# Row maxima of two attentions taken one and a half heads ahead, with the prologues rearranged and the output turned later in the head

## The chip, the cores and the metric

One Trainium2 chip, one core. The metric is the device time of one execution in microseconds (us): the kernel before has a median of 4091.08 us over three runs (4083.86 to 4094.99).

## What is computed

Four layers on a batch of 4 sequences of 1024 tokens of width 256; each layer is an attention-like mixer and a feed-forward part, each with a residual and a layer norm. The change is in the softmax attention of the last two layers only. What the two have in common, cut to the core:

```python
scores = q @ k.T * scale              # per head, 1024 x 1024
scores = where(causal, scores, -inf)
w = softmax(scores, axis=-1)          # exp(s - max(s)) / sum
ctx = w @ v
```

Layer 2's (called a2) has 16 heads of width 16, each with its own keys and values; layer 3's (a3) has 8 heads of width 32 that share one key and value head.

## The kernel before

The kernel handles one batch entry after another (four "batches"): three in a loop and the last one unrolled behind it. In each, both attentions are calls of `attention` (L339). `build` (L1947), `batch` (L2248) and `middle` (L2376) call it. A call is one block in which every engine runs its own list in order, tied to the others by semaphores. Heads are counted n = i * U + u with U = 4; a2 runs heads 0 to 3, then a loop over i, then the last four; a3's two groups of four are both unrolled.

What one head needs, and who does it:

- **Stacks.** ScalarE (`cast_head`, L423) and GpSimd (`stack`, L490) lay the query (and, in a2, the key) out as sums of bf16 terms. TensorE turns a stack into the bank TP in two parts (`turn_part`, L543; in a2 part 0 is K and part 1 is Q, in a3 both are Q), and VectorE copies each part out (`untangle_part`, L777). This is three heads ahead (AHEAD).
- **Maxima.** The row maxima come from coarse scores on their own banks: twelve chunks (L363), for each block of 128 queries one or two chunks of at most 512 keys, by TensorE (`maxima`, L583: L595, and L599 adds the mask on the diagonal) into two banks S1 in turn. VectorE reduces each (L788). A chunk may be written only when the one two before it has been reduced (`mx_taken`, L591). Widths of chunks 0 to 11 in columns: 128, 256, 384, 512, 512, 128, 512, 256, 512, 384, 512, 512; chunks 4, 6, 8 and 10 have no mask. When all twelve are reduced, VectorE splits the maxima into three bf16 terms (`split_maxima`, L792, five small instructions), TensorE turns them into rows 96 to 98 of TP (`turn_maxima`, L603), and ScalarE places them beside the query (`place_maxima`, L735), so that the score matmul subtracts them itself. TP is one bank: before the output is turned into it, the copies and the placed maxima must have left it.
- **Scores.** `scores` (L552) makes the causal score blocks in five segments: four of eight blocks and one of four. After each four blocks it calls `one_chunk` (one maxima chunk), and the head calls it once more behind each segment. ScalarE takes the exponent of a segment (`expo`, L724, L732), GpSimd zeroes above the diagonal (L336).
- **Weighing.** `weigh` (L612, L635) multiplies a segment by the values into the bank O; a head weighs its segments 0 to 2 at its end, and its segments 3 and 4 in the next head's segment 1. VectorE takes O out (`take_out`, L806, L817), TensorE turns it (`turn_out`, L640, L645), VectorE divides by the row sum (`divide`, L819).

The maxima run two heads ahead. TensorE's list for a full head: segment 0 with chunks 0 to 2; segment 1 with 3 and 4, turn the next head's maxima, turn part 0, weigh the former head's last two segments, chunk 5; segment 2 with 6 and 7, turn part 1, chunk 8; segment 3 with 9 and 10, turn the former head's output, chunk 11; segment 4, weigh segments 0 to 2. VectorE's: chunks 0 to 4, copy part 0, take the output out, chunks 5 to 7, copy part 1, chunks 8 and 9, divide, chunks 10 and 11, split.

The prologue of a call makes three heads' stacks and all chunks of heads 0 and 1, with dummy matmuls (`core.busy`, L97, L100) between them: 18 at the start, 16 ahead of heads 1 and 2, 3 after each turned part, 2 after each chunk. In it VectorE also sets rows 96 to 98 of KT to one (L848): four memsets in a2, one in a3.

## Time and profile before

| | |
|---|---|
| median of three runs | 4091.08 us (4083.86 to 4094.99) |
| the profiled execution | 4090.05 us, its span 4088.3 us |
| TensorE matmul / weight load busy | 3628.5 us (89%) / 2735.4 us (67%) |
| VectorE / ScalarE / GpSimd busy | 57% / 48% / 24% |
| reduces of the maxima, L788, in the looped batches | 864, 445.5 us |
| mean granted TensorE clock | 0.969 |

Busy shares are means over stages with different limits. TensorE's matmuls overlap, so that a busy share of it is no measure of its peak. In a timeline row the first number is the start in us from the span's start, the second the time to the end of the merged group, then engine, line, operation, output and input with their shapes and the count; in brackets is the idle time before it and what ended it. A window's row gives the busy time and count of each engine, the granted clock (1.00 is 2.4 GHz), the share of the DMA engines and GB/s.

### The profile page before, as it was taken

How to read it: one execution, taken by the hardware profiler on the slowest of the kernel's cores; microseconds unless marked ns; L12 is line 12 of the kernel's file. 1: busy time of each engine (PE TensorE's matmuls, PEld its weight loads, DVE VectorE, ACT ScalarE, POOL GpSimd, SP SyncE). 2: the span in 40 equal slices, each digit the busy share in tenths (PEclk: the TensorE clock that was granted, in tenths of full speed). 3: DMA queues.
4: the chain of work that ended last, by engine and by line, in shares of the span. 5: the costliest groups of instructions: out<-in, count | busy, mean ns of one | idle time of the engine just before them, and what ended most of it. 6: DMA issues, size and time to landing. Idle time of an engine off the chain costs nothing. (4 is left out here: it accounts for less than half of the span.)

```text
span 4088.3 us, 84716 instructions
## 1 busy us (share of the span) xinstructions
PE 3628.5 (89%) x32526; PEld 2735.4 (67%) x32526; DVE 2350.7 (57%) x5487; ACT 1946.6 (48%) x3116; POOL 983.4 (24%) x1701
## 2 busy tenths in 40 slices
PE   5789998998979998898897999889899799888998
PEld 3468666776657766676665786567676577656776
DVE  6554586655436458665543645856544355585656
ACT  5952356344664336534566432653456642364421
POOL 4502132313210213221321021422232001242212
PEclk7999999998989999999998999999999899999999
DMA  5620000101212000100221200010021120001012
GB/s 186 238 83 32 6 2 4 52 1 55 82 40 85 24 1 2 53 3 1 71 68 48 93 6 1 2 55 1 1 94 50 42 93 6 1 2 45 2 58 95
DMA packets 59505, 182.55 MB, mean 45 GB/s; under 512 B 8534, under 2 KB 10328, under 8 KB 54520
## 3 DMA queue, kind: packets, MB, share of 16 engines
q1 hardware_dynamic: 59128, 177.43, 12.1%
q8 instruction: 248, 4.06, 0.4%
q14 instruction: 129, 1.06, 0.1%
HBM read 148.44 MB, written 28.97 MB: 43 GB/s over the span
## 5 line engine op out<-in xcount | busy, mean ns | idle before, releaser
L788 DVE TENSOR_REDUCE a_MX<-a_S 128x1 f32<-128x512 f32 (+2 forms) x864 | 445.5, 552 | 68.1 <-PE a_S L599 55.6
L732 ACT ACTIVATE a_P<-a_S 128x1024 f32<-128x1024 f32 (+1 forms) x360 | 333.1, 939 | 290.4 <-PE a_S L572 289.9
L1332 ACT ACTIVATE next_a_P<-next_bank 128x1024 f32<-128x1024 f32 (+1 forms) x240 | 225.3, 939 | 238.9 <-PE next_bank L1260 197.9
L595 PE MATMUL a_S<-a_KT,a_QT 96*128 96x512 bf16 (+2 forms) x864 | 284.8, 332 | 42.3 <-DVE a_MX L788 39.7
L572 PE MATMUL a_S<-a_QT,a_KT 99*128 99x128 bf16 (+6 forms) x1680 | 283.2, 276 | 3.8 <-ACT a_P L732 2.6
L2728 POOL TENSOR_TENSOR h_hl<-h_g,h_hh 128x512 fp32r<-128x512 f32 (+1 forms) x102 | 131.1, 1286 | 451.9 <-DVE h_hh L133 451.9
L1339 ACT ACTIVATE next_a_P<-next_a_P 128x1024 f32<-128x1024 f32 (+1 forms) x240 | 231.4, 966 | 0.0
L635 PE MATMUL a_O<-a_P,a_Vh 128*32 128x128 f32 (+1 forms) x5184 | 224.6, 276 | 4.4 <-POOL a_P L336 3.0
L336 POOL TENSOR_SCALAR_AFFINE_SELECT a_P<-a_P 128x128 f32<-128x128 f32 (+2 forms) x360 | 126.3, 363 | 365.2 <-ACT a_P L732 342.8
L1284 PE MATMUL next_bank<-next_a_P,next_a_Vh 128*32 128x128 f32 x3456 | 150.8, 290 | 55.6 <-ACT next_a_P L1339 39.4
L635 PEld LDWEIGHTS a_O<-a_P,a_Vh 128*32 128x32 f32 (+1 forms) x5184 | 182.0, 118 | 24.2 <-issue 11.4
L572 PEld LDWEIGHTS a_S<-a_QT,a_KT 99*128 99x128 bf16 (+1 forms) x1680 | 134.8, 98 | 78.0 <-issue 16.2
L2776 DVE SCALAR_TENSOR_TENSOR h_g<-h_g,h_pg 128x512 f32<-128x512 f32 (+1 forms) x102 | 70.1, 687 | 190.2 <-ACT h_g L2705 189.8
L595 PEld LDWEIGHTS a_S<-a_KT,a_QT 96*128 96x128 bf16 x864 | 83.4, 97 | 140.4 <-DVE a_MX L788 93.2
L100 PE MATMUL a_S<-h_w0qkv 128*128 128x384 f32 x714 | 171.1, 366 | 3.3 <-PEq L210 2.2
L1538 ACT ACTIVATE c_rs<-c_mv,eps 128x1 f32<-128x1 f32 x168 | 49.4, 294 | 245.3 <-DVE c_mv L1502 242.4
L1260 PE MATMUL next_bank<-next_a_QT,next_a_KT 128*128 128x128 bf16 (+2 forms) x864 | 160.1, 282 | 0.0
L1284 PEld LDWEIGHTS next_bank<-next_a_P,next_a_Vh 128*32 128x32 f32 x3456 | 84.0, 112 | 95.2 <-ACT next_a_P L1339 46.8
L1501 DVE BATCH_NORM_STATS2 c_st<-c_ps 128x6 f32<-128x256 f32 x120 | 51.8, 432 | 147.7 <-PE c_ps L1452 147.7
L100 PEld LDWEIGHTS a_S<-h_w0qkv 128*128 128x128 f32 x714 | 120.1, 190 | 10.6 <-issue 4.7
L599 PE MATMUL a_S<-negqb,ident 128*128 128x128 bf16 x576 | 126.9, 220 | 0.0
L1642 POOL TENSOR_TENSOR f1hl<-f_g,f1hh 128x512 fp32r<-128x512 f32 x48 | 62.0, 1291 | 227.7 <-DVE f1hh L133 227.7
(1155 smaller groups left out, 10389.7 us busy)
## 6 DMA issues: line engine op xcount, KB each, us to landing
h_shares<-gates SPq DMA_DIRECT2D x48, 256.0 KB, 4.4
f3uph<-cut_wup_h SPq DMA_DIRECT2D x12, 768.0 KB, 6.3
f3upl<-cut_wup_l SPq DMA_DIRECT2D x12, 768.0 KB, 7.7
f_w0f<-tern_w0f SPq DMA_DIRECT2D x6, 1024.0 KB, 6.2
f3dnh<-cut_wdn_h SPq DMA_DIRECT2D x15, 384.0 KB, 3.3
f3dnl<-cut_wdn_l SPq DMA_DIRECT2D x15, 384.0 KB, 3.9
X<-in_x SPq DMA_DIRECT2D x8, 512.0 KB, 3.6
out_tokens<-X SPq DMA_DIRECT2D x8, 512.0 KB, 2.6
```

The costliest lines, as they stand in the source:

```text
L100: self.nc.tensor.matmul(bank[:, 0:w.shape[2]], w[:, 0, 0:P], w[:, 1, :], start=True, stop=True, skip_group_check=True)
L572: last = nc.tensor.matmul(dst, KT[0:r, u if kper else 0, j, kb * P:(kb + 1) * P], QT[0:r, u, j, qb * P:(qb + w) * P], start=first, stop=en ...
L595: last = nc.tensor.matmul(dst, QT[0:ROWS, u, 0, qb * P:(qb + 1) * P], KT[0:ROWS, u if kper else 0, 0, a * P:e * P], start=True, stop=(e <= ...
L599: last = nc.tensor.matmul(dst[:, (e - a - 1) * P:(e - a) * P], ident[:, :], negq[:, :], start=False, stop=True, skip_group_check=True)
L635: last = nc.tensor.matmul(O[gr * GW:(gr + 1) * GW, sl * P:(sl + 1) * P], v, p, start=(s == 0 and r == 0), stop=True, skip_group_check=True)
L732: nc.scalar.activation(Pb[(u * NS + s) % NPB][:, 0:w], src[:, 0:w], ACT.Exp, scale=50.0 if cap else scale).then_inc(exp_done, 1)
L788: nc.vector.tensor_reduce(MX[:, qb, (a // 4):(a // 4) + 1], S1[(u * NC + ci) % 2][:, 0:(e - a) * P], AX.X, ALU.max).then_inc(mx_taken, 1)
L1260: last = nc.tensor.matmul(dst, self.KT[:, n // 4 % 2, kb * P:(kb + 1) * P], self.QT[:, n % 2, qb * P:(qb + w) * P], start=True, stop=qb != kb,
L1284: last = nc.tensor.matmul(self.O[gr * self.GW:(gr + 1) * self.GW, sl * P:(sl + 1) * P], self.Vh[:, n // 4 % 2, kb, :], self.Pb[g % self.NP ...
L1332: nc.scalar.activation(self.Pb[g % self.NPB][:, 0:w], self.Sp[g % 2][:, 0:w], ACT.Tanh, scale=0.25 / 50.0).then_inc(self.tanh_done, 1)
L1339: nc.scalar.activation(p, p, ACT.Exp, scale=50.0).then_inc(self.exp_done, 1)
L2728: self.nc.gpsimd.tensor_tensor(self.H[1][k % 2][0:r, j, :], self.G[n % self.SLOTS][0:r, :], f32(self.H[0][k % 2][0:r, j, :]), ALU.subtract ...
```

## The change

It sets EARLY = 6. Maxima of a full head n are now chunks 6 to 11 of head n + 1, then chunks 0 to 5 of head n + 2, in the same twelve places of both lists. The split of head n + 1's maxima follows its chunk 11, that is at the sixth place; TensorE turns them after segment 3 (it was after segment 1), and ScalarE places them after segment 3's exponent. The output is turned after two of the three weighings at the head's end, behind the wait for the placed maxima, and VectorE divides last in its list. The wait for the earlier division stands one segment later.

The prologue makes the twelve chunks of head 0 and six of head 1, with one dummy after each; the parts of heads 1 and 2 are turned between them, and the blocks of 16 dummies are gone. The memsets of KT stand at VectorE's start. Head 14 of a2 and head 6 of a3 now have six chunks, and had none.

The diff, cut to its core ("@@" lines name the engine's list and the part):

```diff
+    EARLY = 6
...
+        def ahead_chunks(n):
+
+            return ([(1, x) for x in range(EARLY, NC) if more(n, 1)] + [(2, x) for x in range(EARLY) if more(n, 2)])
...
@@ tensor: prologue
+                def warm_maxima(u, cs):
+                    for x in cs:
+                        maxima(0, u, [x])
+                        core.busy(Sp[1], 1)
...
-                for u in range(AHEAD):
-                    if u:
-                        core.busy(Sp[1], 16)
-                    for x in range(2):
-                        turn_part(0, u, x)
-                        core.busy(Sp[1], 3)
-                    if u == 1:
-                        turn_maxima(0, 0)
-                    for x in range(NC if u < 2 else 0):
-                        maxima(0, u, [x])
-                        core.busy(Sp[1], 2)
+                for x in range(2):
+                    turn_part(0, 0, x)
+                    core.busy(Sp[1], 3)
+                warm_maxima(0, range(0, 4))
+                turn_part(0, 1, 0)
+                warm_maxima(0, range(4, 8))
+                turn_part(0, 1, 1)
+                warm_maxima(0, range(8, NC))
+                turn_part(0, 2, 0)
+                core.busy(Sp[1], 3)
+                turn_maxima(0, 0)
+                warm_maxima(1, range(0, EARLY // 2))
+                turn_part(0, 2, 1)
+                core.busy(Sp[1], 3)
+                warm_maxima(1, range(EARLY // 2, EARLY))
@@ tensor: head
-                    chunk = iter(range(NC))
+                    chunk = iter(ahead_chunks(n))
                     def one_chunk():
-                        c = next(chunk, None)
-                        if kx and more(n, 2) and c is not None:
-                            maxima(*at(i, u, 2), [c])
+                        d, c = next(chunk, (0, None))
+                        if d:
+                            maxima(*at(i, u, d), [c])
                     for s in range(NS):
-                        if s == 0 and late(n, 2):
+                        if s == 1 and late(n, 2):
                             pe.wait_ge(y_done, i * U + u - 1)
                         scores(i, u, s, one_chunk)
                         if kx and s == 2 and more(n, AHEAD):
                             turn_part(*at(i, u, AHEAD), 1)
                         if s == 1:
-                            if kx and more(n, 1):
-                                turn_maxima(*at(i, u, 1))
                             if more(n, AHEAD):
                                 turn_part(*at(i, u, AHEAD), 0)
-                        if s == min(3, NS - 1) and late(n, 1):
-
-                            if more(n, AHEAD):
-                                pe.wait_ge(untangled, tuses(*at(i, u, AHEAD)) + PERG)
-                            if kx and more(n, 1):
-                                pe.wait_ge(m_placed, i * U + u + 2)
-                            turn_out(*before)
+                        if s == 3 and more(n, 1):
+                            turn_maxima(*at(i, u, 1))
                         if s == NS - 1:
-                            for x in range(NS - 2):
+                            weigh(i, u, 0)
+                            weigh(i, u, 1)
+                            if late(n, 1):
+                                if more(n, AHEAD):
+                                    pe.wait_ge(untangled, tuses(*at(i, u, AHEAD)) + PERG)
+                                if more(n, 1):
+                                    pe.wait_ge(m_placed, i * U + u + 2)
+                                turn_out(*before)
+                            for x in range(2, NS - 2):
                                 weigh(i, u, x)
@@ scalar: head
-                        if s == 1 and kx and more(n, 1):
+                        if s == 3 and more(n, 1):
                             place_maxima(*at(i, u, 1))
@@ vector: prologue
+                for x in range(KT.shape[1]):
+                    nc.vector.memset(KT[ROWS:ROWS + 3, x, 0, :], 1.0).then_inc(ones_set, 1)
...
-                for u in range(AHEAD):
-                    untangle_part(0, u, 0)
-                    untangle_part(0, u, 1)
-                    if kx and u < 2:
-                        maxima(0, u, range(NC))
-                        split_maxima(0, u)
-                    if kx and u < 2:
-                        for x in range(u * KT.shape[1] // 2, (u + 1) * KT.shape[1] // 2):
-                            nc.vector.memset(KT[ROWS:ROWS + 3, x, 0, :], 1.0).then_inc(ones_set, 1)
+                untangle_part(0, 0, 0)
+                untangle_part(0, 0, 1)
+                maxima(0, 0, range(0, 4))
+                untangle_part(0, 1, 0)
+                maxima(0, 0, range(4, 8))
+                untangle_part(0, 1, 1)
+                maxima(0, 0, range(8, NC))
+                split_maxima(0, 0)
+                untangle_part(0, 2, 0)
+                maxima(0, 1, range(0, EARLY // 2))
+                untangle_part(0, 2, 1)
+                maxima(0, 1, range(EARLY // 2, EARLY))
...
@@ vector: head
-                    if kx and more(n, 2):
-                        maxima(*at(i, u, 2), range(0, 5))
+                    todo = ahead_chunks(n)
+
+                    def take_maxima(a, e):
+                        for d, x in todo[a:e]:
+                            maxima(*at(i, u, d), [x])
+                            if (d, x) == (1, NC - 1):
+                                split_maxima(*at(i, u, 1))
+
+                    take_maxima(0, 5)
                     if more(n, AHEAD):
                         untangle_part(*at(i, u, AHEAD), 0)
                     if late(n, 1):
                         take_out(*before)
-                    if kx and more(n, 2):
-                        maxima(*at(i, u, 2), range(5, 8))
+                    take_maxima(5, 8)
                     if more(n, AHEAD):
                         untangle_part(*at(i, u, AHEAD), 1)
-                    if kx and more(n, 2):
-                        maxima(*at(i, u, 2), range(8, 10))
-                    if late(n, 1):
+                    take_maxima(8, 10)
+                    if late(n, 1) and EARLY == 0:
                         divide(*before)
-                    if kx and more(n, 2):
-                        maxima(*at(i, u, 2), range(10, NC))
-                    if kx and more(n, 2):
-                        split_maxima(*at(i, u, 2))
+                    take_maxima(10, NC)
+                    if late(n, 1) and EARLY:
+                        divide(*before)
```

## Rows read from the trace of the kernel before

**Rows 1.** windows of a2 and a3: prologue, then heads, batch one
```profile
498.01:532.12 34.11, 31.19 (x212) 24.39 (x213) 21.91 (x45) 5.69 (x18) 12.12 (x29) 1.00 0.01 1
532.12:691.49 159.37, 141.59 (x2082) 93.58 (x2081) 128.03 (x313) 102.79 (x144) 60.86 (x164) 1.00 0.01 2
737.13:772.07 34.94, 33.56 (x234) 26.19 (x235) 20.54 (x44) 5.75 (x12) 10.67 (x17) 1.00 0.00 0
772.07:870.29 98.22, 95.96 (x1137) 73.35 (x1137) 59.33 (x137) 48.31 (x56) 22.24 (x52) 1.00 0.01 2
```

**Rows 2.** waits in full heads of a2: total, times, longest
```profile
PEld a_S L595 <- DVE a_MX L788: 20.3, 39, 0.9
```

**Rows 3.** timeline of TensorE, one a2 head: start, length, engine, line
```profile
561.64 0.39 PE L572 MATMUL a_S<-a_QT,a_KT 99*128 99x512 bf16 x1
...
563.02 0.34 PE L595 MATMUL a_S<-a_KT,a_QT 96*128 96x384 bf16 x1 [0.49 <-DVE a_MX L788]
...
564.38 0.61 PE L608 MATMUL a_TP<-ident,a_MS 128*3 128x128 bf16 x8
564.92 0.65 PE L539 MATMUL a_TP<-ident,a_Ks 128*96 128x128 bf16 x8
...
569.33 0.39 PE L595 MATMUL a_S<-a_KT,a_QT 96*128 96x512 bf16 x1 [0.47 <-DVE a_MX L788]
569.55 0.39 PE L645 MATMUL a_TP<-s_identf,a_OT 128*128 128x128 f32 x2
...
570.40 1.53 PE L635 MATMUL a_O<-a_P,a_Vh 128*32 128x128 f32 x48
571.86 0.39 PE L572 MATMUL a_S<-a_QT,a_KT 99*128 99x512 bf16 x1
```

**Rows 4.** timeline of VectorE, the same a2 head
```profile
562.67 0.62 DVE L788 TENSOR_REDUCE a_MX<-a_S 128x1 f32<-128x128 f32 x2
...
563.45 1.78 DVE L788 TENSOR_REDUCE a_MX<-a_S 128x1 f32<-128x384 f32 x3 [0.16 <-PE a_S L599]
565.61 0.69 DVE L775 COPY a_KT<-a_TP 96x1024 bf16<-96x1024 bf16 x1 [0.37 <-PE a_TP L539]
566.43 0.42 DVE L817 COPY a_OT<-a_O 128x256 f32<-128x256 f32 x1
...
569.98 0.21 DVE L824 RECIPROCAL a_RC<-a_TP 128x8 f32<-128x8 f32 x1 [0.24 <-PE a_TP L645]
...
571.74 0.17 DVE L796 TENSOR_REDUCE a_M<-a_MX 128x8 f32<-128x16 f32 x1
```

**Rows 5.** timeline of TensorE, one a3 head and the next one's start
```profile
796.55 0.61 PE L572 MATMUL a_S<-a_QT,a_KT 99*128 99x512 bf16 x2
...
809.66 0.61 PE L572 MATMUL a_S<-a_QT,a_KT 99*128 99x512 bf16 x2
```

**Rows 6.** groups of VectorE's reduces by shape, a2
```profile
L788 DVE TENSOR_REDUCE a_MX<-a_S 128x1 f32<-128x512 f32 x96 | 63.2, 685 | 1.6 <-PE a_S L595 1.0
...
L788 DVE TENSOR_REDUCE a_MX<-a_S 128x1 f32<-128x128 f32 x32 | 9.2, 286 | 4.7 <-PE a_S L599 4.1 <-DVE a_MS L803 0.2
```

**Rows 7.** timeline of VectorE in a2's prologue
```profile
510.62 2.56 DVE L788 TENSOR_REDUCE a_MX<-a_S 128x1 f32<-128x512 f32 x4 [0.15 <-PE a_S L595]
```

**Rows 8.** timeline of TensorE, first maxima of a2 and of a3
```profile
505.38 0.23 PE L595 MATMUL a_S<-a_KT,a_QT 96*128 96x128 bf16 x1 [0.20 <-DVE a_QT L775]
...
746.33 0.23 PE L595 MATMUL a_S<-a_KT,a_QT 96*128 96x128 bf16 x1 [0.20 <-DVE a_QT L775]
```

**Rows 9.** timeline of GpSimd in a2's prologue
```profile
509.14 0.43 POOL L472 TENSOR_TENSOR a_Qs<-a_RQ,a_Qs 128x128 bf16<-128x128 f32 x1
```

**Rows 10.** timeline of TensorE, start of the last head of a2, of a3
```profile
683.35 1.04 PE L572 MATMUL a_S<-a_QT,a_KT 99*128 99x512 bf16 x5
...
857.55 1.93 PE L572 MATMUL a_S<-a_QT,a_KT 99*128 99x512 bf16 x10
```

**Rows 11.** timeline of ScalarE in the a2 head: maxima placed
```profile
565.22 1.02 ACT L737 ACTIVATE a_QT<-a_TP 3x1024 bf16<-3x1024 bf16 x1
```

More of the change, by code:

```diff
@@ L830, in _ @@
                 copy = lambda o, x: nc.vector.tensor_copy(o, x)
-                if cap:
-                    cast_head(dve, copy, 0, 0, 0)
-                    cast_head(dve, copy, 0, 1, 1)
+                for x in range(KT.shape[1]):
+                    nc.vector.memset(KT[ROWS:ROWS + 3, x, 0, :], 1.0).then_inc(ones_set, 1)
                 if not kper:
@@ L836, in _ @@
                         untangle(KT[:, 0, j, :], j)
-                if cap:
-                    nc.vector.memset(QT[ROWS:P, :, :, :], 0.0).then_inc(ones_set, 1)
-                    nc.vector.memset(KT[ROWS:P, :, :, :], 0.0).then_inc(ones_set, 1)
-                for u in range(AHEAD):
-                    untangle_part(0, u, 0)
-                    untangle_part(0, u, 1)
-                    if kx and u < 2:
-                        maxima(0, u, range(NC))
-                        split_maxima(0, u)
-                    if kx and u < 2:
-                        for x in range(u * KT.shape[1] // 2, (u + 1) * KT.shape[1] // 2):
-                            nc.vector.memset(KT[ROWS:ROWS + 3, x, 0, :], 1.0).then_inc(ones_set, 1)
+                untangle_part(0, 0, 0)
[10 more added lines that the diff above has]
+                maxima(0, 1, range(EARLY // 2, EARLY))
+                if EARLY == NC:
+                    split_maxima(0, 1)
                 def head(i, u, n):
                     before = (i, u - 1) if u else (i - 1, U - 1)
-                    if kx and more(n, 2):
-                        maxima(*at(i, u, 2), range(0, 5))
+                    todo = ahead_chunks(n)
[5 more added lines that the diff above has]
+                    take_maxima(0, 5)
                     if more(n, AHEAD):
```

## Prediction

> **What bounds it now.** I read the windows of the two attentions first, then the waits, then one head of each attention on the engines' timelines. One batch holds an attention a2 of sixteen heads and an attention a3 of eight; the four batches repeat each other to some tenths. In the first batch a2 takes 34.1 us of prologue and 159.4 us of heads, a3 34.9 and 98.2 [rows 1], all at the full granted clock. In a3's heads TensorE is busy 98% of the time: TensorE is the bound, and nothing waits. In a2's heads neither is full (TensorE 141.6 of 159.4, VectorE 128.0), and the waits say why: TensorE's weight loads for the maxima of L595 wait for the reduces of L788 [rows 2]. There are two banks for maxima, so chunk k+2 can be written only when chunk k has been read, and both engines run their lists in order.
>
> One a2 head shows the loop: TensorE starts it at 561.64 and the next at 571.86, 10.22 us; it waits 0.49 before chunk 2 and 0.47 before chunk 10 [rows 3], so it has 9.26 us of work. VectorE waits 0.16, 0.37 and 0.24 [rows 4]: 9.45 us of work. An a3 head runs from 796.55 to 809.66, 13.11 us without a wait [rows 5].
>
> **The hops.** A reduce of 512 columns takes 0.685 us, of 128 0.286 [rows 6]. From the start of a read to TensorE's next write of that bank is 0.35 for 128 columns (562.67 to 563.02) [rows 3, 4], so 0.06 over the duration: 0.74 for 512, 0.35 for 128. From TensorE's start of a 384-column chunk with its mask to the read is 0.43 (563.02 to 563.45); the same 0.43 I take for 512 without a mask, 0.48 with it. A 512 read, a write and the next read thus need 1.17 us; the trace has exactly that case in the prologue, where 0.15 of VectorE idles behind a 256-column read [rows 7].
>
> **Prologue of a2.** Before, first maximum 505.38 [rows 8], first scores 532.12 [rows 1]: 26.74 us, filled with dummy matmuls between 24 chunks. After, 18 chunks with one dummy each. Then VectorE sets the pace: 0.3 to the first read, 5.6 for twelve reduces (0.60 from start to start for 512 columns, six of them; 0.47, 0.33 and 0.20 for two each of 384, 256 and 128), 1.2 for the two copies between them, 1.0 of waits of 0.1 to 0.4 each, 1.2 for splitting the maxima (571.74 and its four followers), 0.9 for turning them and the first read behind, 3.4 for six more chunks and a copy: 13.6, saving 13.1. The four memsets of KT now stand before the first copy, in a VectorE idle of 5 us, and cost nothing; without that cover they would cost 4. GpSimd's stacks of heads 1 and 2 are ready by 509.6 [rows 9], ahead of their turns. Bounds 10 to 15.
> **Prologue of a3**: 746.33 [rows 8] to 772.07 [rows 1] is 25.74, by the same sum 13.6: saves 12.1.
>
> **Full heads of a2.** The same twelve chunks, but 6 to 11 of the next head come first and 0 to 5 of the one after behind them; the split (1.15 us with its follower) moves from the head's end to between them. Count from VectorE's read of chunk 6. Chunk 8 is read at 1.17 (above), 9 at 1.77, 10 at 2.34. The K copy starts at 3.03 (0.69) [rows 4]; the output copy, behind a weighing, at 3.76, chunk 11 at 4.10, and by the span from one chunk 11 read to the next chunk 0 read (1.87: 0.69, split, start), chunk 0 at 5.97, chunk 1 at 6.18, the Q copy at 6.51, chunk 2 at 7.11, free at 7.72. Only now may TensorE write chunk 4. Behind it, one after another: chunk 4 0.22, a gap and turning the maxima 0.63 (564.38 to 564.92) [rows 3], chunk 5 0.12, the last scores 0.32, two of three weighings 0.97 (570.40 to 571.86 holds three: 1.46), turning the output 0.24, the third weighing 0.49, the next head's scores 0.23, chunk 6: 10.94, read at 11.37. So the head takes 11.37 for 10.22, and TensorE stands 0.56 before chunk 8, 0.18 before 10, 0.37 before 1, 0.79 before 2, 0.32 before 4. Formerly TensorE's tail of weighings lay beside VectorE's chunks 10 and 11 and the split; now VectorE has only two small reduces there and waits for the output (about 1.4) and for chunk 6 (0.5). That moved split is what is late next.
> All heads: head 0 10.7 (no output yet), twelve at 11.37 = 136.4, head 13 (nothing left to turn) 10.4, head 14, which now has six chunks where it had none, 8.55: 166.1. Loop heads pay some 0.17 more in the split, and three loop bounds about 0.35 each on TensorE: 168.5. Before: 532.12 to 683.35 [rows 1, 10] = 151.2. So +17.3, with 0.2 for the last head: +17.5.
>
> **Heads of a3.** The same count with a3's rows: chunk 8 must wait for the read of chunk 6 (1.17 after the write, where TensorE would be there after 0.82): 0.35. Chunk 11 is read at 5.16, behind the output copy, free at 5.90, TensorE ready for chunk 1 at 5.71: 0.19. Chunk 0 is read at 7.03, behind the split, free at 7.38, TensorE ready for chunk 2 at 6.52: 0.86. Sum 1.40: 14.51 for 13.11. Head 0 12.8, four at 14.5, head 5 14.0, head 6 11.5 with its six chunks: 96.3. Before: 772.07 to 857.55 [rows 1, 10] = 85.5. So +10.9.
>
> **The output turned later** costs nothing of itself: the same two or four transposes. It adds a wait for m_placed. ScalarE takes the exponent of segment 3, then places the maxima (1.02) [rows 11], done 9.76 into the a2 count, and TensorE comes at 9.98: covered by 0.2. Behind that wait stand turn_out, a weighing and the next head's scores; VectorE's divide waits for turn_out.
>
> **The sum.** Per batch a2 +17.5 - 13.1 = +4.4, a3 +10.9 - 12.1 = -1.2; +3.2, four times +13. The profiled execution took 4090.05 (span 4088.3 and 1.75 around), 1.0 under the median of 4091.08; against the median 4104. An error of 0.1 in a full head is worth 8 us (56 + 24 heads), of 0.5 in a prologue 4. A measurement of this kernel can tell about 0.3%, 12 us, from no change: the forecast sits on that bound, its own spread 4085 to 4124.
>
> **A rule against the rows.** VectorE shows 9.45 us of work in a head of 10.22, and TensorE waits on it [rows 2 to 4]; my sum takes neither as the bound but the loop through both. The Trainium skill (Perfetto Trace Analysis, Identifying the Most-Contended Engine) ranks VectorE by its occupancy, but warns against matmul busy time for TensorE; by that reading VectorE is a2's bound, and a2's head would come to its 9.45. What the same page says of a gap that repeats, that it can mean too few buffers, speaks for my sum: the rows do show the same two waits in each head.
>
> **Rivals.**
> A, faster: the engines run ahead of each other more than I count, and heads keep their length; only prologues shrink. Per batch -13.1 + 2.0 (head 14) - 12.1 + 2.0 (head 6) = -21.2: 4006. In its extreme a2's full heads fall to VectorE's own 9.45, 14 x 0.77 = 10.8 less a batch: 3963. For it: TensorE's waits are short, and 24 chunks lose their dummies. Against: two banks, which I find nowhere relaxed. It decides if chunk 2 after the split is written less than 0.1 us late. 14%.
> B, slower: the m_placed wait. If ScalarE's placing ends 0.4 us later than I count, the cover of 0.2 is gone and a2's heads pay 0.2, in loops perhaps 0.4: 14 x 0.4 x 4 = 22 on top: 4126. For it: a thin cover; against: a3 has over 1 us of it. 9%.
> C, slower: the clock. All stretches here have the granted clock 1.00, the 2.4 GHz level [rows 1], TensorE 91% busy in a2's prologue and 96% in a3's; after, dummies are halved and it idles a third of the time. A fall to 1.2 GHz for 3 us in each prologue costs about 2 us each, 16 in all: 4120. The Trainium skill (TensorE: Matmul & The Clock Gate, Part 1) says that the slow level is the default and activity lifts it, so the dummies would have had a use. 5%.
> D, the change doesn't do what it says: the prologues stay bound by the stacks, not by chunks, and shrink by under 5 us. Against: the stacks are done early. Heads still lengthen: 28.4 - 10 a batch, 4165. 2%.
>
> **Chances.** Forecast 70%: 36 of it slower by over 0.3%, 32 within, 2 faster. A 14% faster. B, C and D 16%, of which 3 within. So slower 0.49, same 0.35, faster 0.16. The range 4072 to 4132 leaves out A and D and a little of B and the forecast's ends.
>
> **What would show it.** Prologues: from the first maximum to the first scores about 13.6 us in both. In an a2 head of 11.4 us: TensorE waits for L788 before chunks 8, 1, 2 and 4, near 0.8 the longest, and VectorE's reciprocal waits over 1 us for the output. In an a3 head of 14.5 us, waits that weren't there. Heads 14 and 6 some 2 us longer. Wrong if a2's heads come out at or under 10.3, or a3's at 13.1, or if TensorE's granted clock falls in a prologue; B shows as TensorE standing before turn_out.

## The result and the profile after

The changed kernel took 4150.33 us (median of four runs, 4143.34 to 4152.33) against 4087.47 for the kernel before, run beside it: a ratio of 1.0149, 95% interval 1.0128 to 1.017. The forecast was 4104, its range ended at 4132. Slower was the likelier side of it; the size was +63 us where the sum gave +13. The profiled execution took 4143.34 (span 4141.3, before 4088.3), so the rows below explain 53 us of the 63; it was the fastest of the four executions, with the highest mean clock (0.966; the others 0.963 and 0.964).

The windows of a2's and a3's prologue and heads, changed kernel, batch one, answering to [rows 1] (busy time and count of TensorE, its weight loads, VectorE, ScalarE, GpSimd; then granted clock, DMA share, GB/s):

```profile
498.44:519.77 21.33, 17.66 (x135) 12.93 (x136) 17.37 (x33) 7.26 (x22) 12.12 (x29) 1.00 0.00 1
519.77:701.06 181.29, 148.50 (x2090) 93.49 (x2090) 135.72 (x325) 101.41 (x140) 62.23 (x164) 1.00 0.01 1
749.71:772.66 22.95, 20.04 (x157) 14.73 (x158) 15.82 (x32) 7.34 (x14) 10.68 (x17) 1.00 0.00 1
772.66:883.36 110.70, 101.53 (x1146) 73.64 (x1146) 64.11 (x149) 47.06 (x54) 22.22 (x52) 1.00 0.01 2
```

The two prologues lost 12.8 and 12.0 us; the heads gained 21.9 (159.37 to 181.29) and 12.5 (98.22 to 110.70). In a3's heads TensorE is no longer full: 92% for 98%.

TensorE in the first full a2 head, changed kernel; L577 are scores, L600 chunks of maxima, L613 turned maxima, L640 weighings, L650 the turned output. Answers to [rows 3]:

```profile
542.57 0.39 PE L577 MATMUL a_S<-a_QT,a_KT 99*128 99x512 bf16 x1
...
543.97 0.39 PE L600 MATMUL a_S<-a_KT,a_QT 96*128 96x512 bf16 x1 [0.40 <-DVE a_MX L803]
...
547.94 0.28 PE L600 MATMUL a_S<-a_KT,a_QT 96*128 96x256 bf16 x1 [0.23 <-DVE a_MX L803]
...
549.78 0.34 PE L600 MATMUL a_S<-a_KT,a_QT 96*128 96x384 bf16 x1 [1.05 <-DVE a_MX L803]
...
551.17 0.39 PE L600 MATMUL a_S<-a_KT,a_QT 96*128 96x512 bf16 x1 [0.28 <-DVE a_MX L803]
...
552.47 1.08 PE L640 MATMUL a_O<-a_P,a_Vh 128*32 128x128 f32 x32
553.48 0.44 PE L650 MATMUL a_TP<-s_identf,a_OT 128*128 128x128 f32 x2
553.85 0.64 PE L640 MATMUL a_O<-a_P,a_Vh 128*32 128x128 f32 x16
554.43 0.39 PE L577 MATMUL a_S<-a_QT,a_KT 99*128 99x512 bf16 x1
```

The head takes 11.86 us (542.57 to 554.43). TensorE stands before chunks 8, 1, 2 and 4, where it was forecast to (and not before 10); together 1.96 us, two waits of 0.96 before. The long one, 1.05, is before chunk 2: the first that needs the bank whose read comes behind the split.

VectorE in the same head, answering to [rows 4]; L803 reads, L811 to L818 are the split, L790 the K and Q copies, L832 the output copy:

```profile
542.10 0.21 DVE L839 RECIPROCAL a_RC<-a_TP 128x8 f32<-128x8 f32 x1 [1.31 <-PE a_TP L650]
...
543.22 1.02 DVE L803 TENSOR_REDUCE a_MX<-a_S 128x1 f32<-128x512 f32 x2 [0.58 <-PE a_S L600]
...
547.91 0.17 DVE L811 TENSOR_REDUCE a_M<-a_MX 128x8 f32<-128x16 f32 x1
548.12 0.46 DVE L814 TENSOR_SCALAR a_MS<-a_M 128x8 bf16<-128x8 f32 x1
548.61 0.17 DVE L815 SCALAR_TENSOR_TENSOR a_M<-a_M,a_MS 128x8 f32<-128x8 f32 x1
548.81 0.26 DVE L817 CAST a_MS<-a_M 128x8 bf16<-128x8 f32 x1
549.11 0.17 DVE L818 TENSOR_TENSOR a_MS<-a_M,a_MS 128x8 bf16<-128x8 f32 x1
549.43 0.62 DVE L803 TENSOR_REDUCE a_MX<-a_S 128x1 f32<-128x128 f32 x2
```

VectorE idles 1.31 us before the turned output and 0.58 before chunk 6 of the next head: it has nothing to do while TensorE weighs. And two instructions of the split are longer than their neighbours. GpSimd's stack runs beside them, in the changed kernel's timeline:

```profile
548.11 0.43 POOL L482 TENSOR_TENSOR a_RQ<-a2qk,a_Ks 128x128 f32<-128x128 f32 x1
548.61 0.43 POOL L483 CAST a_Ks<-a_RQ 128x256 bf16<-128x256 f32 x1
```

The TENSOR_SCALAR of 548.12 ends at 548.58, just behind GpSimd's 548.54; the CAST ends at 549.07, just behind its 549.04. Over the looped batches each of the split's last four instructions is stretched in some heads: the longest are 0.49 us (L814), 0.43 (L815), 0.54 (L817) and 0.42 (L818), for 0.17 to 0.18 otherwise. The reduce in front of them (L811) is never stretched: 0.17 in all 72.

Last, the clock. Windows of two a2 heads of batch two, and of two of batch four, changed kernel:

```profile
1575.46:1588.60 13.14, 11.09 (x140) 7.00 (x143) 9.73 (x22) 7.12 (x13) 4.95 (x13) 0.87 0.01 1
1588.60:1601.91 13.31, 11.16 (x140) 7.20 (x143) 9.41 (x22) 7.05 (x12) 4.76 (x13) 0.87 0.01 3
3622.19:3634.04 11.85, 9.78 (x140) 6.23 (x142) 9.39 (x23) 6.71 (x11) 4.60 (x13) 1.00 0.01 3
3634.04:3645.95 11.91, 9.77 (x140) 6.21 (x142) 9.28 (x22) 6.71 (x11) 4.55 (x13) 1.00 0.01 2
```

The same instructions take 1.3 to 1.4 us more where the granted clock is 0.87 in the mean. All of a2, from its first memset to a3's, in the four batches of the changed kernel:

```profile
498.48:749.71 251.23, 207.48 (x2439) 143.50 (x2440) 176.51 (x408) 127.81 (x220) 84.51 (x202) 0.99 0.06 23
1519.98:1777.18 257.20, 213.16 (x2440) 147.37 (x2440) 177.34 (x409) 127.87 (x220) 84.46 (x202) 0.96 0.06 23
2546.79:2801.16 254.37, 210.32 (x2440) 144.97 (x2440) 176.88 (x408) 127.86 (x220) 84.50 (x202) 0.97 0.06 23
3567.30:3814.90 247.60, 204.31 (x2440) 140.47 (x2440) 176.15 (x409) 127.81 (x220) 84.17 (x202) 1.00 0.05 19
```

The same windows of the kernel before:

```profile
498.04:737.17 239.13, 211.01 (x2508) 151.99 (x2508) 173.40 (x409) 127.66 (x220) 83.23 (x202) 1.00 0.07 25
1507.64:1748.23 240.59, 212.54 (x2508) 153.51 (x2508) 173.43 (x409) 127.65 (x220) 83.20 (x202) 0.99 0.07 24
2517.64:2758.25 240.61, 212.44 (x2508) 153.41 (x2508) 173.39 (x409) 127.67 (x220) 83.20 (x202) 0.99 0.07 24
3521.33:3762.42 241.09, 212.79 (x2508) 153.51 (x2508) 173.65 (x408) 127.59 (x220) 82.87 (x202) 0.99 0.05 20
```

So a2 and the stretch behind it cost 12.1, 16.6, 13.8 and 6.5 us, 49 of the 53; all the rest, a3 with it, 4. Batch four of the changed kernel keeps the full clock. The other three are up to 9.6 longer (257.20 against 247.60) at a mean clock of 0.96 to 0.99; the kernel before has some of that too, 0.99 in three of its batches.

### The profile page after: what moved, and what is told of

Read it like the earlier page. It is cut to its first block and busy times, and to the rows that moved or that the text cites. A ratio compares the mean times of both kernels' runs of the same rounds, so it can differ in the third digit from the quotient of the medians.

```text
span 4141.3 us, 83538 instructions
## 1 busy us (share of the span) xinstructions
PE 3573.0 (86%) x31876; PEld 2652.2 (64%) x31982; DVE 2368.7 (57%) x5487; ACT 1948.7 (47%) x3116; POOL 987.8 (24%) x1701
## 3 DMA queue, kind: packets, MB, share of 16 engines
q1 hardware_dynamic: 59128, 177.43, 12.1%
## 5 line engine op out<-in xcount | busy, mean ns | idle before, releaser
L803 DVE TENSOR_REDUCE a_MX<-a_S 128x1 f32<-128x512 f32 (+2 forms) x864 | 450.8, 553 | 96.6 <-PE a_S L600 65.6
L600 PE MATMUL a_S<-a_KT,a_QT 96*128 96x512 bf16 (+2 forms) x864 | 288.1, 333 | 119.2 <-DVE a_MX L803 111.5
L577 PE MATMUL a_S<-a_QT,a_KT 99*128 99x128 bf16 (+6 forms) x1680 | 287.9, 277 | 2.5 <-ACT a_P L747 2.3
L600 PEld LDWEIGHTS a_S<-a_KT,a_QT 96*128 96x128 bf16 x864 | 83.3, 96 | 244.0 <-DVE a_MX L803 200.1
L640 PE MATMUL a_O<-a_P,a_Vh 128*32 128x128 f32 (+1 forms) x5184 | 235.0, 280 | 0.0
L640 PEld LDWEIGHTS a_O<-a_P,a_Vh 128*32 128x32 f32 (+1 forms) x5184 | 181.2, 120 | 27.3 <-issue 10.4
L577 PEld LDWEIGHTS a_S<-a_QT,a_KT 99*128 99x128 bf16 (+1 forms) x1680 | 132.8, 98 | 66.4 <-issue 14.2
L1280 PE MATMUL next_bank<-next_a_QT,next_a_KT 128*128 128x128 bf16 (+3 forms) x774 | 135.3, 271 | 0.0
L1280 PEld LDWEIGHTS next_bank<-next_a_QT,next_a_KT 128*128 128x128 bf16 x864 | 73.8, 101 | 64.3 <-issue 38.7
L2663 PE MATMUL h_pg<-XTh,f3uph 128*128 128x512 f32 x204 | 92.9, 455 | 23.2 <-DVE h_g L2796 16.7
```

The lines of the kernel that those rows point to most:

```text
L577: last = nc.tensor.matmul(dst, KT[0:r, u if kper else 0, j, kb * P:(kb + 1) * P], QT[0:r, u, j, qb * P:(qb + w) * P], start=first, stop=en ...
L600: last = nc.tensor.matmul(dst, QT[0:ROWS, u, 0, qb * P:(qb + 1) * P], KT[0:ROWS, u if kper else 0, 0, a * P:e * P], start=True, stop=(e <= ...
L640: last = nc.tensor.matmul(O[gr * GW:(gr + 1) * GW, sl * P:(sl + 1) * P], v, p, start=(s == 0 and r == 0), stop=True, skip_group_check=True)
L803: nc.vector.tensor_reduce(MX[:, qb, (a // 4):(a // 4) + 1], S1[(u * NC + ci) % 2][:, 0:(e - a) * P], AX.X, ALU.max).then_inc(mx_taken, 1)
L1280: last = nc.tensor.matmul(dst, self.KT[:, n // 4 % 2, kb * P:(kb + 1) * P], self.QT[:, n % 2, qb * P:(qb + w) * P], start=True, stop=qb != kb,
L2663: last = nc.tensor.matmul((self.pg, self.pu)[side][:, :], w, x, start=(q == 0), stop=(q == len(mms) - 1))
```

## The experiments

Twelve more kernels. "Full head" is the time from one reciprocal of VectorE to the next in the middle of a2 and of a3, in heads that kept the full clock (1.00) unless another is named. The heading of each run gives its median and its ratio to the kernel before, with the interval.

| run | what it has | us | full head a2, a3 |
|---|---|---|---|
| before | 12 chunks two ahead | 4087 | 10.2 to 11.0, 13.11 |
| changed | 6 chunks two ahead | 4150 | 11.85, 14.54 |
| e1 | new prologue alone | 4027 | as before |
| e2 | changed heads, old prologue | 4220 | 11.85, 14.54 |
| e3, e10, e6 | split behind read 9, 5, 3 | 4207, 4120, 4065 | 12.7 at clock 0.94, 11.55, 11.08; a3 14.9, 14.9, 13.53 |
| e4 | stacks later | 4115 | 11.60, 14.54 |
| e7 | e4, output behind all weighings | 4098 | 11.46, 14.29 |
| e8 | e1, stacks later | 4043 | 10.5 to 11.6, 13.12 |
| e5 | e1, output later | 4027 | 10.1 to 10.2 (one 10.8), 13.39 |
| e12 | e5, split moved | 4163 | 11.4, 14.6 |
| e11 | chunk 11 before the weighing | 4298 | 12.7 at best, 15.5 to 16.0 |
| e9 | e5 in a2, e1 in a3 | 4018 | 10.19, 13.12 |

**The prologue alone: 4026.98 us, 0.9844 (0.9823 to 0.9865).** Before's heads behind the new order of the prologue, with all 24 chunks.

```diff
-                    for x in range(NC if u < 2 else 0):
-                        maxima(0, u, [x])
-                        core.busy(Sp[1], 2)
...
+                warm_maxima(1, range(0, NC // 2))
+                turn_part(0, 2, 1)
+                core.busy(Sp[1], 3)
+                warm_maxima(1, range(NC // 2, NC))
```

> Heads as before (two heads ahead, turned output before the last group of scores), with the new order of the prologue stretched to all 24 chunks. Theory of the prediction (the rearranged prologue and the heads are two separate costs): each prologue sheds the dummies and the pairs of busy calls but keeps all 24 chunks, so it saves about 8 us of 26.7 and 25.7, eight times, -65 us: 4020 to 4030 us. Rival 1 (the emptier prologue lets the clock fall and the first heads pay): 4060 to 4090. Rival 2 (the prologue's length was set by VectorE's 24 reads and two splits, not by the dummies): no more than 3 us each, 4060 or above, with VectorE busy over 90% of the prologue.

As expected. From the first read to the first scores it took 17.0 and 16.8 us (before 26.4 and 25.4, the changed kernel 13.7 and 13.5), at granted clock 1.00. About 60 us were to be had with no chunk moved at all; moving six saves another 3.3 in each of eight prologues, 26 in all. The eight prologues saved some 72: the first head behind each gives part of it back, 10.48 us for 9.25 in a2 and 12.43 for 11.36 in a3. Order and dummies were changed together here, so their shares are not known apart.

**The heads alone: 4219.9 us, 1.0322 (1.0304 to 1.0339).** The changed heads behind a prologue of the old order.

```diff
-                warm_maxima(0, range(0, 4))
...
+                    for x in range((NC, EARLY, 0)[u]):
+                        maxima(0, u, [x])
+                        core.busy(Sp[1], 2)
```

> The changed heads (one and a half heads ahead, turned output among the weighings) with a prologue in the old order, cut to 12 and 6 chunks. Theory 1 (the whole loss is in the heads): the full head of the first stage stays at 11.86 us and that of the second at 14.5, and since the prologue keeps its old order but loses 6 chunks (some 4 us) the time is 4160 to 4190. Rival (the new prologue is what pushes TensorE's clock down in the stages behind it): with an old prologue the stages' falls of the clock go away and the time is 4140 or below, with granted-0.5 time back near 259 us.

The full heads are those of the changed kernel, and the clock falls in a2's heads all the same: the thinner prologue is not what brings it down. The total was expected too low: these prologues (22.2 and 21.7 us from the first read to the first scores) are 8.3 longer than the changed kernel's, 67 in all, and 4150 + 67 is 4217. In the old order, six chunks less with their twelve dummies saved 4 a prologue.

**Where the split stands: behind read 9, 4206.57 us (1.0287, 1.027 to 1.0304); behind read 3, 4064.9 (0.9949, 0.9932 to 0.9965).** One number is changed, for the one 3, for the other 9.

```diff
-    EARLY = 6
+    EARLY = 3
```

> The change with 3 chunks in place of 6 two heads ahead, so that the split stands behind the ninth chunk of a head's list and the turned maxima are read later against it. Theory 1 (the head is longer because VectorE's split stands just before the reads on which TensorE waits at two or three chunks ahead, the chain from chunk 11 to the wait of 1.05 us): the full head of the first stage falls from 11.86 to 11.0 to 11.3, 60 heads' worth is -35 to -50 us, 4100 to 4115. Rival (the length of the head is set by work that has merely been moved, so the wait shows up at another chunk): 11.7 to 11.9, 4135 to 4155.

> The change with 9 chunks in place of 6 two heads ahead: the split stands behind the third read of a head instead of the sixth. Theory 1 (a split anywhere among the reads holds back the two scores slots, so TensorE waits for it wherever it stands): full head of the first stage 11.7 to 12.0 us, and with a prologue 2 us longer each (3 chunks more, eight times) 4160 to 4180. Rival (the split was dear only where it stood, beside GpSimd's stacking and ahead of two turned parts): 11.2 to 11.5 us, 4110 to 4140.

Both first expectations fell, and neither rival's range held the time. A later split was worse, an earlier one better. With it behind read 9 the turned maxima come right after it in TensorE's list, and TensorE waits there too, here in the third full head:

```profile
577.61 0.61 PE L613 MATMUL a_TP<-ident,a_MS 128*3 128x128 bf16 x8 [0.95 <-DVEq L819]
```

Its waits sum to 2.15 us a head for 1.95, and nearly all full heads lose clock (mostly 13.4 us at 0.87 or 0.88), so most of the loss in a2 is the clock. Behind read 3 TensorE's waits sum to 1.0 us a head in place of 2.0. There the split is also clear of GpSimd's stack: L814 never takes more than 0.18.

**The stacks later: 4115.0 us, 1.0073 (1.0057 to 1.009).**

```diff
-                        if s == 1 and ahead:
+                        if s == 3 and ahead:
                             stack(*at(i, u, U), links)
```

> The change with GpSimd's stacking of the next maxima issued two groups of scores later in the head, so that it no longer runs while VectorE splits. Theory 1 (the split's slow 0.46 us instruction, 0.18 before, is a collision with GpSimd's stacking): that instruction is back at 0.18 to 0.22 us, the head is shorter by 0.2 to 0.35 us, and the time is 12 to 20 us less, near 4133. Rival 1 (the slowness comes from something else): it stays at 0.46 and the time is the same, 4150. Rival 2 (later stacks make the turned parts late for TensorE): a new wait of TensorE on GpSimd, 4160 or more.

Theory 1, and more. VectorE's split in this run's timeline:

```profile
545.99 0.18 DVE L814 TENSOR_SCALAR a_MS<-a_M 128x8 bf16<-128x8 f32 x1
546.20 0.17 DVE L815 SCALAR_TENSOR_TENSOR a_M<-a_M,a_MS 128x8 f32<-128x8 f32 x1
546.40 0.18 DVE L817 CAST a_MS<-a_M 128x8 bf16<-128x8 f32 x1
```

Full heads are 0.20 to 0.37 shorter, and a2's heads some 13 us over four batches; TensorE's wait before chunk 2 is 0.69 for 1.05. The profiled executions are 33 us apart. About 12 more of these are fallen clock in a2 and behind it (its four windows are 247.86, 246.29, 246.42 and 244.57 long and have a granted clock of 0.99 and more), and some 8 lie in a3 and outside both attentions. Nearly all the falls inside heads are gone. That the shorter waits did it is not shown: in the run with EARLY = 7 below TensorE waits longer, and few falls come either.

**The same edit on the kernel of the prologue alone: 4043.31 us, 0.9893 (0.9876 to 0.9909).**

> The prologue-only kernel (heads as before) with GpSimd's stacks two groups of scores later: a control for the collision. Theory 1 (the stacks slow only what VectorE does at that moment, and before's head had its split elsewhere, at 0.17 to 0.19 us an instruction): no change, 4020 to 4034. Rival (stacks slow VectorE's reads or TensorE's turned parts too): 4015 or below; or, if the later stacks make the turned parts late, 4040 or above.

The control missed, and confirms the collision from the other side: now the stack meets the split at its old place, in a head where nothing had stretched it.

```profile
566.13 0.34 DVE L808 TENSOR_SCALAR a_MS<-a_M 128x8 bf16<-128x8 f32 x1
566.50 0.17 DVE L809 SCALAR_TENSOR_TENSOR a_M<-a_M,a_MS 128x8 f32<-128x8 f32 x1
566.71 0.26 DVE L811 CAST a_MS<-a_M 128x8 bf16<-128x8 f32 x1
```

GpSimd's stack runs at 566.01 (0.42 us) and 566.50 (0.43), so it ends at 566.43 and 566.93, and the stretched two end at 566.47 and 566.97. TensorE's wait for chunk 2 grows in this head from 0.55 to 0.94 and in the first full head from 0.48 to 1.01; the time grows by 16 us. The expectation's other way to 4040, turned parts that come late, is out: TensorE has no new wait for GpSimd, all its longer ones are for reads.

**The output behind all weighings, stacks later: 4097.87 us, 1.0026 (1.0014 to 1.0038).**

```diff
-                            weigh(i, u, 0)
-                            weigh(i, u, 1)
+                            for x in range(NS - 2):
+                                weigh(i, u, x)
...
                                 turn_out(*before)
-                            for x in range(2, NS - 2):
-                                weigh(i, u, x)
```

> The change with the stacks two groups of scores later, and the turned output behind all six weighings instead of between the second and third. Theory 1 (turning the output between weighings costs 0.2 us as TensorE changes its operand and back): first-stage head 11.3 to 11.4 us against 11.5 to 11.6, 4105 us. Rival 1 (it costs nothing of its own): same as the run with the later stacks alone, 4115. Rival 2 (VectorE's division then comes 0.4 us later and pushes back its first read of the next head, for which TensorE waits): 11.9 us, 4130 or above.

Theory 1: 11.25 us for 11.49 in the first full heads, 11.46 for 11.60 in most others. From the first weighing to the next scores it is 1.72 us in place of 1.96. With both extras away, the kernel runs close to the head that was forecast (11.37) and to the forecast time (4104).

**The later output alone: 4026.82 us, 0.9849 (0.983 to 0.9868).** All 12 chunks two heads ahead, split at the head's end as before, output and turned maxima as in the change.

```diff
+    EARLY = NC
...
+                            if (d, x) == (2, NC - 1):
+                                split_maxima(*at(i, u, 2))
```

> All 12 chunks two heads ahead and the split at the head's end as before, but the turned output among the weighings and the turned maxima after the last group of scores, as in the change; the prologue is the new order with 24 chunks. Theory 1 (what costs is the distance, that is the split in the middle of the reads; the later output costs only what it adds between weighings, 0.1 to 0.3 us a head): 4027 us of the prologue-only run plus 5 to 25, so 4030 to 4050. Rival (the later output costs half or more of the heads' growth, because VectorE stands idle during the weighings and its last reads come too late): 4070 or above, with full first-stage heads of 11.2 us or more.

Even with the prologue's run: a2's full heads are 10.1 to 10.2 (there 10.2 to 11.03), a3's 13.39 (13.11). So the late output gains some 0.3 a head in a2 and costs 0.28 in a3, where TensorE has no wait to hide it in; neither range of the expectation was met. VectorE's end of a head, from this run's timeline, and GpSimd beside it:

```profile
584.11 0.69 DVE L803 TENSOR_REDUCE a_MX<-a_S 128x1 f32<-128x512 f32 x1 [0.23 <-PE a_S L604]
584.83 0.17 DVE L811 TENSOR_REDUCE a_M<-a_MX 128x8 f32<-128x16 f32 x1
...
585.67 0.52 DVE L818 TENSOR_TENSOR a_MS<-a_M,a_MS 128x8 bf16<-128x8 f32 x1
586.39 0.21 DVE L839 RECIPROCAL a_RC<-a_TP 128x8 f32<-128x8 f32 x1 [0.21 <-DVE a_MS L818]
```
```profile
585.53 0.64 POOL L336 TENSOR_SCALAR_AFFINE_SELECT a_P<-a_P 128x512 f32<-128x512 f32 x1 [0.42 <-ACT a_P L747]
```

The split fills just the time in which TensorE weighs, and the reciprocal waits for the split, not for TensorE. The split is stretched here too, 1.36 us from its first start to its last end for 1.01 without a collision: its last instruction, with two inputs, takes 0.52 for 0.17 and ends at 586.19, GpSimd's at 586.17. At this place the head is 10.19 all the same.

**Two tries at hiding the split beneath the 24 weighings of the second segment: 4120.4 us (1.0081, 1.0064 to 1.0098) and 4298.46 (1.0504, 1.0487 to 1.0522).** The first has EARLY = 7. The second keeps 6, but multiplies and reads chunk 11 earlier:

```diff
                                 turn_part(*at(i, u, AHEAD), 0)
+                            one_chunk()
...
-                    take_maxima(0, 5)
+                    take_maxima(0, 6)
```

> The change with 7 chunks in place of 6 two heads ahead: the split stands behind the fifth read, which is just ahead of the copy of the turned keys, where TensorE has its 24 weighings (0.86 us) and 8 turns to do. Theory 2 (what decides is whether TensorE has work that needs no read while VectorE splits; behind read 3 or 5 it has, behind 6 or 9 it hasn't): first-stage full head 11.0 to 11.2 us, 4065 less 2 chunks in 8 prologues (-9) or level with it: 4050 to 4075. Rival (each chunk moved one head nearer costs alike, 0.29 us a head, as 11.0 at split 3 and 11.86 at split 6 would give on a line): 11.5 to 11.6 us, 4115 to 4130.

> The change with its 6 chunks two heads ahead, but chunk 11 (the sixth of a head's list) multiplied before the 24 weighings of the second group and read before the copy of the turned keys, so that the split runs under these weighings. The prologue stays at 13.7 and 13.5 us. Theory 2 (the place of the split against TensorE's other work decides, not how many chunks are one head ahead): full head 11.0 to 11.4 us, 4085 to 4120. Rival (the count decides): 11.8 us, 4145 to 4155.

The theory that any TensorE work beside the split would do fell twice. With EARLY = 7 TensorE waits 1.3 to 1.4 us before chunk 2, and the K copy and the output copy stand on VectorE between the split and the read that it waits for:

```profile
571.40 0.34 PE L600 MATMUL a_S<-a_KT,a_QT 96*128 96x384 bf16 x1 [1.40 <-DVE a_MX L803]
```

With chunk 11 early it waits 1.57 and 1.65 there, and the granted clock falls in almost every head (0.74 to 0.99 in batch one). Our reading, which no run tests by itself: something long on TensorE is not enough, VectorE must also have nothing else queued between the split and the next read. The rival of the first run, a price for each chunk moved, was met in its numbers (11.55 us, 4120); the run that follows these two moves no chunk and decides against it as the main cause.

**The split moved and nothing else: 4162.71 us, 1.019 (1.0173 to 1.0207), against 4026.82 without the move.** All chunks where they were in the run of the later output.

```diff
-            MX = sb("MX", [P, NT, 2], F32)
+            MX = sb("MX", [P, 2, NT, 2], F32)
...
-                            if (d, x) == (2, NC - 1):
-                                split_maxima(*at(i, u, 2))
...
+                    take_maxima(5, 6)
+                    if more(n, 1):
+                        split_maxima(*at(i, u, 1))
```

> The run with the later output alone (all 12 chunks two heads ahead, new prologue with 24 chunks), with one thing changed: the finished maxima of the next attention are split behind the sixth read of the next head, where the change has its split, instead of at the head's end beside the weighings. No chunk moves; the raw maxima get a second buffer so that this is free of races. Theory 3 (TensorE needs nothing from VectorE during its 48 weighings, some 2 us, and before's split of 0.95 us filled VectorE's time there; moved among the reads it is paid in TensorE's waits, and VectorE idles beside the weighings instead): full head of the first stage 11.3 to 11.9 us against 10.2, that of the second 14.0 to 14.5 against 13.4, and 4100 to 4150 us. Rival (the head grew because half of its chunks belong to the next attention, whose maxima are due in this head): 10.2 to 10.5 us, 4025 to 4045.

Theory 3: the heads grow with the split's place alone (a3's 14.6 and the time lie just above the ranges, 14.5 and 4150). Two rows of TensorE, then two of VectorE, in one head of this run:

```profile
552.53 0.39 PE L600 MATMUL a_S<-a_KT,a_QT 96*128 96x512 bf16 x1 [1.32 <-DVE a_MX L803]
...
554.06 0.39 PE L600 MATMUL a_S<-a_KT,a_QT 96*128 96x512 bf16 x1 [0.47 <-DVE a_MX L803]
```
```profile
555.40 0.69 DVE L803 TENSOR_REDUCE a_MX<-a_S 128x1 f32<-128x512 f32 x1 [0.23 <-PE a_S L604]
557.00 0.21 DVE L839 RECIPROCAL a_RC<-a_TP 128x8 f32<-128x8 f32 x1 [0.91 <-PE a_TP L650]
```

TensorE's waits grow from 0.47 (one wait, in the first full head of the run of the later output) to 1.79, VectorE idles 0.91 for the output, and the head goes from 10.07 to 11.41; later heads go from 10.19 to 11.43, a3's from 13.39 to 14.60. The split is stretched in both runs (1.36 us there, 1.35 in this head), so the whole 1.2 to 1.3 comes from where it stands. The changed kernel's a2 head is another 0.4 longer (11.85 for 11.43), and that goes with the six chunks moved; in a3 they cost nothing more (14.54 for 14.60). More than half of a2's full heads lose clock on top, 25 of 44. Windows of such a pair:

```profile
545.60:557.00 11.40, 9.62 (x140) 6.13 (x143) 9.34 (x22) 6.05 (x8) 4.10 (x12) 1.00 0.00 0
557.00:569.87 12.87, 11.09 (x140) 7.00 (x144) 9.33 (x22) 7.38 (x13) 5.01 (x13) 0.87 0.01 3
```

**The best of both: 4018.33 us, 0.9829 (0.9812 to 0.9845).** The heads of the run of the later output in a2, those of the prologue alone in a3, chosen by `kper` (true in one attention, false in the other) at ten places, of which one:

```diff
-                        if s == 3 and more(n, 1):
+                        if s == (3 if kper else 1) and more(n, 1):
                             place_maxima(*at(i, u, 1))
```

> The new prologue in both stages; in the first stage the heads of the run with the later output alone (full head 10.19 us), in the second the heads of before (13.11 us). Theory (the stages are independent, so their costs add): against the prologue-only run the first stage is 3.4 to 4.5 us shorter a batch and the rest equal, 4027 - 15, so 4008 to 4018 us. Rival (the turned output that comes late in the first stage's last head delays the second stage, or the gain is eaten by TensorE's clock): 4024 or above.

The heads are those of the two runs (10.19 and 13.12), and each attention's heads take what they took there, 152.9 and 92.7 us from the first scores to the last. The time lies at the upper end of what was expected: in the profiled executions a2's heads are 16 us shorter than with the prologue alone, the whole 9. It is 1.7% faster than the kernel before and 3.2% faster than the changed one.

## Why the prediction was right and wrong

The forecast was +13 us, the profiled execution gave +53. On top of the 13 lie about 17 us of a2's heads, 15 of fallen clock, 6 of a3's heads and 2 of prologues.

**Prologues: right**, to some tenths. From the first maximum to the first scores they take 14.0 us in a2 (505.75 to 519.77) and 13.8 in a3 (758.84 to 772.66), against 13.6 each; they saved 12.7 and 11.9 where 13.1 and 12.1 stood.

**Full a2 head: the mechanism was right, the size failed.** The step "count from VectorE's read of chunk 6" took 1.87 us from the read of chunk 11 to that of chunk 0, because before's split had that length. In its new place it took 2.24: the split now runs beside GpSimd's stack. "Turning the output 0.24, the third weighing 0.49" came to 0.37 and 0.58. Together that is 0.59; the steps ahead of chunk 0 ran 0.13 under the count, which leaves about the 0.49 that the head was longer (11.86 for 11.37). "The output turned later costs nothing of itself" failed with it. Undoing the first gave 0.20 to 0.37 a head, the second 0.24 in the first full heads and 0.14 in most others, and 11.25 to 11.47 was left for a count of 11.37. In batch one a2's heads cost 21.9 us and not 17.5. The 10.22 of the prediction is the shortest of before's full heads, which run up to 11.0; its sum is not touched by that, as it compares windows.

The Trainium skill (SBUF — State Buffer, SBUF: two separate sides) has a rule that pointed here: VectorE and GpSimd share a pair of ports as an exclusive lock, whoever starts first holds it for its whole instruction, and the other blocks; of VectorE's instructions those in a two-port mode take part, and those with two SBUF inputs while GpSimd reads SBUF. The trace agrees: both lengthened instructions end within 0.04 us of GpSimd's own end, in other heads those with two inputs are stretched too, and the reduce never is. At 548.61, where the two engines start together, VectorE's instruction keeps its 0.17. Which mode VectorE ran in, no row shows. The prediction reads no row of what GpSimd does beside the split's new place.

**Full a3 head: the number was right, partly by luck.** It is 14.54 for 14.51, but the growth was to be 1.40 of waits, and TensorE's waits are 0.87:

```profile
801.96 0.39 PE L600 MATMUL a_S<-a_KT,a_QT 96*128 96x512 bf16 x1 [0.18 <-DVE a_MX L803]
808.45 0.34 PE L600 MATMUL a_S<-a_KT,a_QT 96*128 96x384 bf16 x1 [0.69 <-DVE a_MX L803]
```

The later output, put at nothing, costs 0.28 there (13.39 for 13.11 in the run that has it alone); the last 0.3 stays unexplained. All its heads cost 12.5 for 10.9; the rest lies in heads 0, 6 and the last (+0.7).

**The clock: failed.** Rival C looked for falls in the prologues, at 16 us. There the granted clock stays 1.00. It falls in a2's heads, where TensorE waits 1 us in one piece, and in the stretch between a2 and a3. That of batch one was 45.64 us at clock 1.00 and is now:

```profile
701.06:749.71 48.65, 41.35 (x215) 37.12 (x216) 23.42 (x51) 19.14 (x59) 10.20 (x9) 0.93 0.30 115
```

That stretch has the same work in both kernels. From a2's first scores to its last the four batches take 176.8, 182.8, 179.9 and 176.4 us, so falls cost 6 in the second and 3 in the third. From there to a3's first maximum they take 62.3, 62.2, 62.2 and 59.2, before 59.0, 60.4, 60.5 and 60.5: 5.6 more in all. Together that is 15 of the 53. The run of the prologue alone has nearly the same fall between a2 and a3 (61.8, 61.8, 61.9 and 60.4), with before's heads, so that part does not come from the longer heads. What makes a head fall isn't settled: batch four runs the same waits with none, and with EARLY = 7 TensorE's waits are about 1.3 to 1.4 in one piece and 1.7 to 1.9 a head, yet its full heads in batches one, two and four keep the clock at 1.00.

**Rival A** (heads keep their length) and **D** are out by the rows. **Rival B** is out: TensorE's waits in the head are all for reads, none stands before the turned output. That the forecast sat near the bound of 12 us is where the sum came out; the two failed terms, the a2 head and the clock, carried the measured time past its range.

What stays open: why the split behind read 3 (11.08 us a head) is 0.5 cheaper than behind read 5 (11.55) and behind read 6 with the stacks out of its way (11.60); the collision accounts only for the 0.3 between that and the changed kernel. TensorE's waits are shorter there (1.0 for 1.7), which does not say why.

## What to carry to other kernels

Before moving a block of work to "where the engine has time", look at what the other engine does at its old place: here VectorE's 1 us split had been free because TensorE was weighing beside it and needed nothing. Moved behind read 6 with nothing else changed it cost 1.2 to 1.3 us a head, and none of the places tried among the reads was free; the cheapest, behind read 3, ran at 11.08 for 10.19. Then read the third engine's timeline at the new place, since a duration taken from the old place holds only with the old neighbours. And test the two halves of a change alone: half of this one (the prologue's order) is worth 60 us, and the other took it back twice over.

## What the runs showed of the hardware

Short VectorE instructions (0.17 to 0.18 us) stretched to as much as 0.54 us in the changed kernel beside GpSimd's of some 0.4 to 0.6 us, and the ones shown ended within 0.04 us of these: TENSOR_SCALAR and CAST with one input, SCALAR_TENSOR_TENSOR and TENSOR_TENSOR with two. The 128x8 TENSOR_REDUCE in the same chain took 0.17 each of 72 times. Where both engines started together (548.61), VectorE's took its usual 0.17. The stretch cost time at one place (among the reads, 0.20 to 0.37 us a head) and none at another (0.52 for 0.17 beside the weighings, at 10.19 a head).

A head with the granted clock at 0.87 took 1.3 to 1.5 us longer than its twin at 1.00. With the later stacks nearly all heads kept the clock; but the length of TensorE's waits alone does not tell which heads fall: waits of 1.05 us went with falls in some heads of the changed kernel and with none in others, and with EARLY = 7 waits of 1.3 to 1.4 went with none in three of the four batches.
